# Transposes of attention probabilities as two row tiles of 64 queries, one PSUM bank per block of queries

**Profile.** How to read it: one execution, slowest core, us unless ns; L and a number is a source line. 1 busy time by engine, 2 the same in 40 slices (tenths; PEclk the granted TensorE clock), 3 DMA queues, 4 the chain that set the end, 5 groups by cost and what they waited for, 6 DMA issues and landing times. The chain is left out here.

```text
span 4766.4 us, 145823 instructions
## 1 busy us (share of the span) xinstructions
PE 4474.4 (94%) x55808; PEld 3543.9 (74%) x55808; DVE 2506.1 (53%) x4046; ACT 2699.9 (57%) x7799; POOL 1800.1 (38%) x1173
## 2 busy tenths in 40 slices
PE   5999999999999999999999999799999999999998
PEld 3666666666666666666666666699999999999998
DVE  2565656656565565656656566333444444444443
ACT  3666666666666666666666666244444444444443
POOL 3445444454454545445455454200222222222221
PEclk9999999999999999999999999899999999999999
DMA  4445445454444545545455455401021121121100
GB/s 130 117 126 127 124 126 126 127 127 125 125 125 123 131 116 131 125 125 128 122 129 125 125 126 128 128 36 71 0 106 53 53 106 48 57 106 44 62 35 35
DMA packets 737434, 486.12 MB, mean 102 GB/s; under 512 B 548859, under 2 KB 683003, under 8 KB 733309
## 3 DMA queue, kind: packets, MB, share of 16 engines
q1 hardware_dynamic: 737020, 479.59, 36.0%
HBM read 310.92 MB, written 168.57 MB: 101 GB/s over the span
## 5 line engine op out<-in xcount | busy, mean ns | idle before, releaser
L1132 POOL TENSOR_TENSOR arena<-arena 128x784 f32<-128x784 f32 x512 | 765.3, 1495 | 1348.6 <-DVE arena L924 1347.7
L788 ACT ACTIVATE arena<-ps,arena 128x196 f32<-128x196 f32 x2048 | 841.4, 423 | 446.3 <-DVE arena L918 446.2
L845 ACT ACTIVATE arena<-ps,gate_bias 128x128 f32<-128x128 f32 x1824 | 571.0, 364 | 802.3 <-PE ps L730 802.3
L730 PE MATMUL ps<-arena 128*128 128x128 f32 x7296 | 873.4, 276 | 55.2 <-DVE arena L1033 53.3
L730 PEld LDWEIGHTS ps<-arena 128*128 128x128 f32 x7296 | 840.1, 192 | 69.3 <-DVE arena L1033 67.2
L723 PE MATMUL ps<-arena 128*128 128x128 f32 x7296 | 866.2, 275 | 11.6 <-POOL arena L1180 11.6
L723 PEld LDWEIGHTS ps<-arena 128*128 128x128 f32 x7296 | 841.0, 192 | 12.0 <-issue 12.0
L485 PE MATMUL ps<-arena 128*128 128x512 f32 x1536 | 768.3, 623 | 3.7 <-DVE arena L892 2.8
L1180 POOL COPY arena<-arena 128x1024 f32<-128x1024 f32 x76 | 150.4, 1980 | 1269.3 <-PE ps L730 1258.5
L556 PEld LDWEIGHTS ps<-arena 128*98 128x98 f32 x4096 | 463.9, 130 | 182.7 <-issue 167.9
L778 ACT ACTIVATE arena<-arena 32x512 f32<-32x512 f32 x512 | 578.1, 1129 | 9.4
(11 more groups left out here) (58 smaller groups left out, 4461.5 us busy)
## 6 DMA issues: line engine op xcount, KB each, us to landing
arena<-v_scratch SPq DMA_DIRECT2D x1024, 98.0 KB
arena<-in_x SPq DMA_DIRECT2D x128, 512.0 KB, 4.3
arena<-k_scratch SPq DMA_DIRECT2D x256, 225.5 KB, 3.8
arena<-tn_scratch SPq DMA_DIRECT2D x9, 4096.0 KB, 21.4
k_scratch<-arena SPq DMA_DIRECT2D x64, 512.0 KB, 3.7
v_scratch<-arena SPq DMA_DIRECT2D x64, 512.0 KB, 4.4
t_scratch<-arena SPq DMA_DIRECT2D x256, 128.0 KB, 4.2
tn_scratch<-arena SPq DMA_DIRECT2D x256, 128.0 KB, 3.2
```

The lines of the kernel that those rows point to most:

```text
L730: last = mm(ps[:, 3 * (r % 2) + k, COLS * m:COLS * m + COLS], w_h[:, k, kt, P * m:P * m + P], prev[:, kt, :], start=False, stop=(m == G - ...
L788: last = copy(probs[u % BUFS][:, s, :], ps[:, S_BANK + s // 2, 256 * (s % 2):256 * (s % 2) + KEYS], ACT.Exp, bias=nmx[u % BUFS][:, s:s + 1 ...
L845: last = nc.scalar.activation(gate[k][:, COLS * m:COLS * m + COLS], ps[:, 3 * (r % 2) + k, COLS * m:COLS * m + COLS], GATES[k], bias=gate_ ...
L1132: nc.gpsimd.tensor_tensor(probs[u % BUFS], probs[u % BUFS], rc[u % BUFS].unsqueeze(2).to_broadcast([P, HPG, KEYS]), ALU.mult)\
```

**Old kernel.**

- median of 3 runs: 4773.34 us (4767.18 to 4776.81)
- profiled execution, its own time: 4768.18 us
- its span: 4766.4 us
- PE busy: 4474.4 us (94%)
- PEld busy: 3543.9 us (74%)
- DVE busy: 2506.1 us (53%)
- ACT busy: 2699.9 us (57%)
- POOL busy: 1800.1 us (38%)
- transposes (L556): first starts at 103.0 us, last at 3000.0 us
- granted TensorE clock, mean: 0.982

**Task.**

```python
# x: (8, 256, 64, 64) float32; 8 heads of 32; blocks of 8x8 queries, windows of 14x14 keys (halo 3)
x = x + conv_ref(_ln_c(x))        # block attention, below
t = _to_tokens(x)                 # (8, 4096, 256)
t = t + ffn_ref(_ln_t(t))         # a recurrence over the 4096 tokens, gates i, f, c, o
x = _from_tokens(t, x)

# conv_ref, for every head and block of 64 queries:
attn = jnp.einsum('bnqd,bnkd->bnqk', q * SCALE, k) + _pos_bias(q, height_rel, width_rel)
attn = jnp.where(mask[None, :, None, :], jnp.finfo(attn.dtype).min, attn)
attn = jax.nn.softmax(attn, axis=-1)                 # 64 x 196
out = jnp.einsum('bnqk,bnkd->bnqd', attn, v)
...
out = jnp.einsum('bchw,oc->bohw', out, w_out) + b_out[None, :, None, None]
```

**Patch.** Each transpose of all 128 queries (two blocks) becomes two transposes of 64 queries, one on the upper 64 rows of the array and one on the lower 64. The turned block of the upper rows goes to one bank of PSUM, that of the lower rows to the other, where before a bank held one half of the keys for both blocks. TensorE now waits for both copies of the unit before at once, ahead of the first transpose, and each wait is an instruction of its own. The two signals that the banks are full are given by the last two transposes; before, the first was given after the first four. The copies and the weighing follow the new order of the data.

```diff
--- before.py
+++ after.py
@@ -129,7 +129,7 @@
         k_st = carve(G, BAND)
         v_st = carve(TILES, C)
         probs = [carve(HPG, KEYS) for _ in range(BUFS)]
-        p_t = [carve(2, HPG, P) for _ in range(2)]
+        p_t = [carve(2, 2, HPG, Q) for _ in range(2)]
         o_b = [carve(G, BAND) for _ in range(2)]
         tn_b = carve(G, BAND)
         xs = carve(BAND)
@@ -549,13 +549,18 @@
                 last.then_inc(s_ready, 1)
 
             def turn_probs(n, u):
-                pe.wait_ge(pn_ready, count(n, UNITS, u + 1))
+                wait_alone(pe, pn_ready, count(n, UNITS, u + 1))
+                await_alone(pe, pt0_evac, count(n, UNITS, u))
+                await_alone(pe, pt1_evac, count(n, UNITS, u))
                 for kh in range(2):
-                    await_(pe, (pt0_evac, pt1_evac)[kh], count(n, UNITS, u))
                     for s in range(HPG):
-                        last = nc.tensor.transpose(ps[0:KH, PT_BANK + kh, P * s:P * s + P],
-                                                   probs[u % BUFS][:, s, KH * kh:KH * kh + KH], ident)
-                    last.then_inc(pt_ready, 1)
+                        for par in range(2):
+                            rows = slice(Q * par, Q * par + Q)
+                            lo = Q * (HPG * kh + s)
+                            last = nc.tensor.transpose(ps[0:KH, PT_BANK + par, lo:lo + Q],
+                                                       probs[u % BUFS][rows, s, KH * kh:KH * kh + KH], ident[rows, rows])
+                            if kh == 1 and s == HPG - 1:
+                                last.then_inc(pt_ready, 1)
 
             def weigh_values(n, u):
 
@@ -573,7 +578,7 @@
                             lo = P * g + Q * par
                             last = mm(ps[D * j:D * j + D, O_BANK, lo:lo + Q],
                                       v_t[n[1] % 2][0:KH, 2 * duo + par, kh, D * h:D * h + D],
-                                      p_t[u % 2][0:KH, kh, slot, Q * par:Q * par + Q],
+                                      p_t[u % 2][0:KH, par, kh, slot, :],
                                       start=(kh == 0 and par == 0), stop=(kh == 1 and par == 1), skip_group_check=True)
                 last.then_inc(o_ready, 1)
 
@@ -792,7 +797,7 @@
             def keep_turned(n, u):
                 await_(act, o_ready, count(n, UNITS, u - 1))
                 act.wait_ge(pt_ready, count(n, 2 * UNITS, 2 * u + 1))
-                copy(p_t[u % 2][0:KH, 0].rearrange("p l q -> p (l q)"), ps[0:KH, PT_BANK, :], ACT.Copy).then_inc(pt0_evac, 1)
+                copy(p_t[u % 2][0:KH, 0].rearrange("p h l q -> p (h l q)"), ps[0:KH, PT_BANK, :], ACT.Copy).then_inc(pt0_evac, 1)
 
             def step(n):
                 before, after, ahead = row(n, -1), row(n, 1), row(n, 2)
@@ -926,7 +931,7 @@
             def keep_turned(n, u):
                 await_(dve, o_ready, count(n, UNITS, u - 1))
                 dve.wait_ge(pt_ready, count(n, 2 * UNITS, 2 * u + 2))
-                cp(p_t[u % 2][0:KH, 1].rearrange("p l q -> p (l q)"), ps[0:KH, PT_BANK + 1, :]).then_inc(pt1_evac, 1)
+                cp(p_t[u % 2][0:KH, 1].rearrange("p h l q -> p (h l q)"), ps[0:KH, PT_BANK + 1, :]).then_inc(pt1_evac, 1)
 
             def keep_result(n, duo):
                 await_(dve, y_ready, count(n, 2, -2))
```

**Predicted.** TensorE was taken to bound the attention stage; 1.01 - 0.85 = 0.16 us gained a unit made 80 us in all, less a quarter for scores waiting on exponentials, 60 us: 4713 us expected, within 4640 to 4805.

**Outcome.** The kernel now needs 1.9% more time.

| | before | after |
|---|---|---|
| median | 4773.2 us | 4864.33 us (4833.58 to 4890.15, 4 runs) |
| span of the profiled execution | 4766.4 us | 4831.7 us |
| granted TensorE clock, mean | 0.982 | 0.956 |
| last transpose starts at | 3000.0 us | 3064.7 us |

The changed kernel takes 1.019 times as long, 95% interval 1.0129 to 1.025. All of the loss lies in the attention stage: its last transpose starts 65 us later, and the span is 65 us longer. The profiled execution is the fastest of the four; their times follow their clocks (4834 us at 0.956, 4864 at 0.951, 4865 at 0.952, 4890 at 0.946).

The account below looks back on a forecast made before the run.

Parts of the forecast that it names:

- TensorE bounds the attention stage: Attention stage: TensorE's pieces follow nearly without a gap, so transpose time is paid in full, 512 times.
- weight loads and streams of two row tiles run side by side: Small transposes on TensorE: if two row tiles overlap, a pair costs only 98 columns of loading, 0.093 us.
- 0.75 was the estimate: Sixteen small transposes of a unit: eight pairs at 0.093 us take 0.75 us.
- the 0.093 us taken from the pace of 128-column loads: Weight load of 98 columns on TensorE: near 0.95 ns a column, estimated 0.093 us a pair.
- 0.10 was allowed: Ahead of a unit's transposes: emptying the array when the tile shape changes adds 0.10 us.
- The 1.01 us that the sum took for the eight large transposes: A unit before the change: eight transposes take 1.01 us from their start to the start of the scores.
- 80 in the sum: Transposes of the attention stage: 1.01 - 0.85 = 0.16 us gained a unit, 80 us in all.
- a quarter, 20 us: Scores in units with little other work: they wait for exponentials as copies start later; a quarter off leaves 60 us.
- 36.9 us put down to ScalarE ahead of the scores: TensorE's waits in the attention stage: the largest, before the scores, is 36.9 us over the stage, called small.
- The prediction's own strongest rival: Transposes: loads do not overlap, sixteen cost 1.49 us, kernel about 5020 us; slower by over 0.2% had chance 0.23.

**Why the prediction was wrong.**

The prediction was 4713 us, 60 us faster. The kernel became 91 us slower, 4864 against 4773 us.

**What caused the slowdown.** The row tiles do the transposes faster, as forecast, and two costs that the prediction didn't have more than took it back. First, TensorE stands idle at the end of each pass of the attention loop, 106.8 us in 27 jumps instead of 42.8. Second, it works at half clock for 343 us of the attention stage instead of 99. With the rows written out, so that there is no jump, the changed kernel took 4758 us, 106 less. With 64 streamed columns instead of one in its variance matmuls, which costs hardly any array time (1.93 against 1.88 us a job), it took 4779 us, 86 less. With both it took 4653 us, 212 less. The kernel before with both took 4725 us: with jump and clock out of the way the row tiles are faster, by 73 us.

**Step by step.**

- That TensorE bounds the attention stage was right in the main: without its idle time at the jumps and without most of the half clock the kernel was 212 us faster. But it is not bound alone: of the 107 us of idle time that went with the jumps some 54 came back as waits for GpSimd.
- That weight loads and streams of two row tiles run side by side was right, and the gain was larger than said. Sixteen small transposes took 0.58 us where 0.75 was the estimate; a pair takes 0.073 us, so a load of 98 columns does not need the 0.093 us taken from the pace of 128-column loads. The change of tile shape costs 0.09 us where 0.10 was allowed. The 1.01 us that the sum took for the eight large transposes are those of a unit with the weighing directly ahead; in most units they took 0.97. The Trainium skill, page "TensorEngine Tiling (Array Packing)", section "Key Properties", says that tiles load and multiply in parallel and that a change of tiling mode drains the engine. The trace agrees with both, at 0.58 us for the sixteen and 0.09 us for the change. Net the trace gives 512 x 0.39 - 430 x 0.09 = 161 us of array time saved at full clock (some 430 units have a job other than the weighing directly ahead of the transposes, and only there the change cost anything), against 80 in the sum.
- The sum took off a quarter, 20 us, because the later signals would make the scores wait for the exponentials. They did not: with the signals and waits of the change alone, and neither jump nor low clock in the way, the kernel took 4726 us against 4725 without them. The wait that came stands elsewhere, ahead of the weighing for VectorE's copy, once a row: 35.8 us in the changed kernel against 5.0 before.
- The step that failed is the one that wasn't there: the sum took the array's durations as fixed and TensorE as fed without a break. The idle time at the jump was in the rows already, 36.9 us put down to ScalarE ahead of the scores, and was passed over as small; and nothing was said of the clock. What the runs showed in its place is idle time of 106.8 us at the jumps instead of 42.8, and 343 us at half clock instead of 99. The prediction's own strongest rival, loads that do not overlap, did not happen either (its 5020 us also left out the 0.10 us for the change of shape, some 50 us over the stage).

**The jump.** TensorE's sequencer was 11 or 12 matmuls (as the profile records them, a float32 matmul as two) ahead of the array at every jump, with large transposes as with small ones. The branch at the end of the loop takes about 3.6 us, and the next matmul starts another 0.8 to 0.9 us behind it; only the work that these 12 still hold hides that. Before, that was half a projection job and eight large transposes, 2.89 us; with sixteen small transposes last in the loop it is 0.54 us. So the idle time per jump went from 1.57 to 3.98 us.

**The clock.** The granted clock fell mainly at two places: at the jump, and behind the variance job, which streams one column per weight load. At the jumps there were 3 stretches of half clock before, 10 us in all, and 27 after, 113 us; behind the variance jobs 24 before, 82 us, and 40 after, 184 us; elsewhere 1 and 11, 7 and 48 us. Behind the variance job come the small transposes, which stream half the columns of the large ones, and then often a wait of about 1 us for GpSimd; which of these two made the falls there more frequent was not tested apart. With the wider variance matmuls alone no stretch behind a variance job was left, 167 us remained, and 130 of them began at the jumps. With no jump either it was 41 us. In the kernel before the same two edits left 7 us, but gave only 43 us of time. The Trainium skill, page "TensorE: Matmul & The Clock Gate", section "Part 1: The HAM clock gate", says that the clock is gated to half by how busy the array has lately been. The places of the stretches here agree with it.

**The price of half clock.** The four runs of the changed kernel go from 4834 us at a mean clock of 0.956 to 4890 us at 0.946: 56 us for about 103 us more at half clock, 0.55 us for each. Between profiled executions with one and with 64 streamed columns it comes out lower: 60 us for 174 us in the whole span, 0.34 for each, and 119 us for 314 us with rows written out, 0.38. A part of what the clock gives back there goes into longer waits for GpSimd.

**The sum, for the profiled executions.** Saved array time -161 us; idle time at the jumps +64; half clock (343 - 99) x 0.34 to 0.55 = +83 to +134; waits for VectorE ahead of the weighing +31, for GpSimd about +19. That is +36 to +87, and the span grew by 65. The terms overlap, as idle time at half clock is counted twice.

**What stays open.** Without jump and with the wide variance matmuls the row tiles gain 73 us of the 161. Of the 88 that are missing, 41 instead of 7 us at half clock make some 12 to 19 us, waits for GpSimd 33 us and idle time before the weighing 21 us, read from the traces and not tested one by one; about 15 to 22 us stay without a cause. With the rows written out but one streamed column, half clock stayed at 350 us: the stretches at the jumps were gone, but those behind the variance jobs grew to 287 us, and why they did was not tested. The signals and waits alone, with the loop in place, made the kernel 104 us slower than before (4871 us), with each branch at 5.0 us and two packets of instructions arriving in it, and with 214 us at half clock. With rows written out and wide variance matmuls they cost nothing, so the loss came through the jump and the clock behind it. That 32 more instructions moved the code so that the jump needs two packets is a guess: a pass fetched 13 packets instead of 12, but so did a pass of the changed kernel, with one packet in each branch. Whose packets they are was not tested.

**What to carry to other kernels.**

In a long loop whose jump back fetches instructions (here a packet of 16384 bytes in a branch of 3.6 us), look at what stands last: it should be a job with much time in few matmuls, since only 11 or 12 queued matmuls hid the branch here; or write the loop out (106 us here), and compare any change of code length with the loop out of the way. A change that gives the array less to stream can cost its clock; if jobs that are bound by weight loads stand nearby, let them stream more columns in the same time (86 us here). Judge a saving on TensorE only after reading the granted clock and the "issue" waits of both kernels.

**What the runs showed of the hardware.**

- Row tiles: sixteen transposes of 64 x 98 float32 probabilities in 0.58 us at full clock, 0.036 us each, against 0.97 us for eight of 128 x 98. Going from a full-array shape to two row tiles took 0.09 us.
- TensorE's sequencer was 11 or 12 matmuls, with their weight loads, ahead of the array at all 27 jumps of four kernels (before, changed, changed with wide variance matmuls, and before with the signals and waits alone).
- A taken branch back over a loop body of about 1400 weight loads and control instructions and 1290 matmuls took 3.5 us in the median with one packet of 16384 bytes of instructions in it, and 4.9 to 5.0 us with two. Over the changed kernel's longer body, 1416 matmuls, it took 3.64 us with one.
- A matmul with a 128-column weight load takes the same time within 3% with 1 and with 64 streamed columns (1.88 and 1.93 us for the sixteen), and what it streamed decided whether the clock held behind it: in the changed kernel 40 stretches of half clock began there with 1 column, none with 64.
